# A gated linear attention and a quantised feed-forward layer on one core: small vector operations moved, the schedule reordered, waits split or filled

### What is the reference?

```python
x = x + xattn(layernorm(x), ctx, ctx, ...)      # x, ctx: 8 x 512 x 256 f32, 4 heads of 64
x = x + ffn(layernorm(x), w_gate, w_up, w_down) # 256 -> 768 -> 256

def xattn(q, k, v):                             # mLSTM in its parallel form, per batch row and head
    ig, fg = gates(concat(q, k, v))             # with biases b_igate, b_fgate
    log_D = causal(cumsum(log_sigmoid(fg)) differences) + ig
    m = max(log_D, -1);  D = exp(log_D - m)
    C = (q @ k.T / 8) * D
    h = C / (max(|sum(C)|, exp(-m)) + 1e-6) @ v
    return layernorm_per_head(h) * (1 + ln_weight)

def ffn(x):                                     # act_qdq: 16-bit integers, one scale for the whole tensor
    x = act_qdq(x)
    up, gate = act_qdq(x @ Wu.T), act_qdq(x @ Wg.T)   # weights in 4 bits, blocks of 32
    gate = act_qdq(gate * qdq_u16(sigmoid(gate)))
    return act_qdq(gate * up) @ Wd.T
```

### What does the change do?

Attention: the negated means are made by VectorE in operations with one input, and the shift of each norm (mean times 1/std) is made by GpSimd right behind its power; the power of the first norm is taken for groups of rows. Gate biases are added on ScalarE while the gate row leaves PSUM, and VectorE reads gates, row maxima and states from PSUM. The low weight halves are made by GpSimd from weights that are already scaled. The order and the lags of the steps are new on all engines.

Feed-forward: ScalarE makes the x integers of blocks 1 to 7; the first gate integers come in three pieces, the first output integers in two halves on two engines; TensorE runs filler matmuls ahead of the gate and the down stage; the last row's results and stores go by chunk.

```diff
@@ GpSimd
-            def ln1_rstd(r):
-                pool.wait_ge(s["ln1_var"], r + 1)
-                pool.tensor_tensor(out=rs1[:, r, :], in0=v1[:, r, :], in1=mhalf[:, 0:NC], op=ALU.pow)\
-                    .then_inc(s["ln1_rstd"], 1)
+            def ln1_rstd(i):
+                rows = LN1_ROWS[i]          # (0:1, 1:2, 2:4, 4:8)
...
+                pool.tensor_tensor(out=rs, in0=v, in1=mhalf[:, 0:n * NC], op=ALU.pow).then_inc(s["ln1_rstd"], 1)
+                pool.wait_ge(s["ln1_rstd"], i + 1)
+                pool.tensor_tensor(out=nm, in0=m, in1=rs, op=ALU.mult).then_inc(s["ln1_nm"], 1)
+            def weight_low(w):
+                cols, _ = blocks_of(w)
+                pool.wait_ge(s["w_high"], w + 1)
+                pool.tensor_tensor(out=w_lo[:, cols], in0=w_nat[:, cols], in1=w_hi[:, cols], op=ALU.subtract)\
+                    .then_inc(s["w_split"], 1)
             def head_rstd(r):
                 pool.wait_ge(s["norm_var"], r + 1)
...
+                cp.link(pool.tensor_tensor(out=g, in0=t6.rearrange("p a b -> p (a b)"), in1=mhalf, op=ALU.pow))
+                pool.tensor_tensor(out=m, in0=half, in1=g, op=ALU.mult).then_inc(s["norm_rstd"], 1)
             def ln2_rstd(r):
                 pool.wait_ge(s["ln2_var"], r + 1)
+                wait(pool, "ln2_out", r - 1)
                 pool.tensor_tensor(out=rs2[:, r % 2, :], in0=v2[:, r % 2, :], in1=mhalf[:, 0:NC], op=ALU.pow)\
                     .then_inc(s["ln2_rstd"], 1)
+                pool.wait_ge(s["ln2_rstd"], r + 1)
+                pool.tensor_tensor(out=nm2[:, r % 2, :], in0=mean2[:, r % 2, :], in1=rs2[:, r % 2, :], op=ALU.mult)\
+                    .then_inc(s["ln2_nm"], 1)
             def step(t):
-                do(head_rstd, t - 3)
-                do(ln1_rstd, t)
-                do(ln2_rstd, t - 4)
-                do(heads, t - 3)
-                do(mask, t - 1, 0)
-                do(weigh_keys, t - 1)
-                do(mask, t - 1, 1)
...
+                do(mask, t, 0)
+                do(weigh_keys, t)
+                do(mask, t, 1)
+                do(head_rstd, t - 1)
+                do(ln2_rstd, t - 2)
+                do(heads, t - 1)
@@ ScalarE
             def gates_row(r):
-                nc.scalar.activation(g_row, psum[:, G, 0:P], ACT.Copy).then_inc(s["gates_row"], 1)
+                nc.scalar.activation(g_row, psum[:, G, 0:P], ACT.Identity, bias=bias_col)\
+                    .then_inc(s["gates_row"], 1)
             def states_out(r):
-                nc.scalar.activation(state[r % 2].rearrange("p c k v -> p (c k v)"), psum[:, I0, 0:3 * KH * VA],
+                nc.scalar.activation(state[r % 2][:, 0].rearrange("p k v -> p (k v)"), psum[:, I0, 0:KH * VA],
                                      ACT.Copy).then_inc(s["state_sb"], 1)
+            def x_integers(b):
+                act.wait_ge(s["xscale_ready"], 1)
+                wait(act, "xs_ready", b - 1)
+                nc.scalar.activation(x16[:, b % 2], x2T[:, b], ACT.Copy, scale=col(3)).then_inc(s["x16_ready"], 1)
+            for b in range(1, 5):
+                x_integers(b)
+            for t in range(3):
+                evacuate(0, t, "mm_gate", "gate_out")
+                x_integers(5 + t)
+            with act.Fori(1, B) as tb:
@@ TensorE
+            def keep_busy(n):
+                for _ in range(n):
+                    nc.tensor.matmul(psum[:, 6, :], wgT[:, 0, 0, 0:P], wgT[:, 0, 0, 0:S], start=True, stop=True)
             pe.sem_inc(s["gate_out"], 3)
+            keep_busy(14)
...
+            pe.wait_ge(s["o_max"], B)
+            keep_busy(12)
@@ VectorE, attention
-            def ln1_nm(r):
-            def norm_shift(r):
-            def ln2_nm(r):
-                dve.wait_ge(s["ln2_rstd"], r + 1)
-                wait(dve, "ln2_out", r - 1)
-                V.scalar_tensor_tensor(nm2[:, r % 2, :], mv2[:, r % 2, :, 0], -1.0, rs2[:, r % 2, :],
-                                       ALU.mult, ALU.mult).then_inc(s["ln2_nm"], 1)
-            def weight_low(w):
...
+                V.tensor_scalar(mean2[:, r % 2, :], mv2[:, r % 2, :, 0], -1.0, None, ALU.mult)
             def gates(r):
                 dve.wait_ge(s["gates_tr"], r + 1)
...
+                f = gate_ps[:, :, NH:2 * NH]
+                V.tensor_reduce(nabs, f.unsqueeze(3), AX, ALU.max, apply_absolute_value=True)\
+                    .then_inc(s["nabs_ready"], 1)
             def arguments(r):
-                cn.link(V.tensor_copy(me.rearrange("p a b -> p (a b)"), psum[:, G, 0:2 * NC * NH]))
-                own, ends = me[:, 0, :], me[:, 1, :]
+                own, ends = psum[:, G, 0:NC * NH], psum[:, G, NC * NH:2 * NC * NH]
+                cn.mark(V.tensor_copy(me, ends))
             def step(t):
-                do(recurrence, t - 3)
-                do(ln2_stats, t - 5)
-                do(gates, t - 2)
-                do(norm_shift, t - 4)
-                do(largest, t - 6)
-                do(ln2_nm, t - 5)
-                do(log_forget, t - 2)
...
+                do(probs, t - 1, 0)
+                do(ln2_stats, t - 3)
+                do(recurrence, t - 1)
+                do(gates, t)
+                do(largest, t - 4)
+                do(log_forget, t)
+                do(probs, t - 1, 1)
...
@@ VectorE, feed-forward
-            with dve.Fori(0, B // 2) as i:          # two blocks at a time: x integers, high, low
...
+            V.tensor_scalar(x16[:, 0], x2T[:, 0], col(3), QMAX, ALU.mult, ALU.min).then_inc(s["xfirst_ready"], 1)
+            x_split(0)
+            for b in range(1, 5):
+                x_split(b)
+            for t in range(3):
+                gate_extremes(0, t)
+                x_split(5 + t)
+            with dve.Fori(1, B) as tb:
...
-            V.tensor_scalar(gq[:, 0, :], gu[:, 0, :], col(15), QMAX, ALU.mult, ALU.min)\
-                .then_inc(s["gq_ready"], 1)
+            first_gates16(0)                        # a third of the row each
...
+            first_gates16(1)
+            first_gates16(2)
...
+            V.tensor_scalar(o16[:, 0, BW // 2:BW], gu[:, 0, BW // 2:BW], col(45), QMAX, ALU.mult, ALU.min)\
+                .then_inc(s["o_half"], 1)
...
-            for p in range(2):
-                result(B // 2 - 1, p)
+            result(B // 2 - 1, 0)
+            for c in range(NC):
+                dve.wait_ge(s["last_mm"], c + 1)
+                V.scalar_tensor_tensor(y_buf[1][:, c, :], psum[:, 2 + c, 0:H], col(48),
+                                       h_back_buf[1][:, c, :], ALU.mult, ALU.add).then_inc(s["last_out"], 1)
```

More of the change, by code:

```diff
@@ L130, in attention_ffn @@
         em = at.take(NC, NH)
-        me = at.take(2, NC * NH)
+        me = at.take(NC * NH)
         args = at.take(ARGS)
@@ L144, in attention_ffn @@
         mv1 = at.take(B, NC, 2)
-        v1, rs1, nm1 = (at.take(B, NC) for _ in range(3))
+        v1, mean1, rs1, nm1 = (at.take(B, NC) for _ in range(4))
         mv2 = at.take(2, NC, 2)
-        v2, rs2, nm2 = (at.take(2, NC) for _ in range(3))
+        v2, mean2, rs2, nm2 = (at.take(2, NC) for _ in range(4))
         t1, t2, t3, t4, t5, t6 = (at.take(NC, NH) for _ in range(6))
@@ L156, in attention_ffn @@
         pick = at.take(3, NH)
-        scan_top, a_scale, a_bias = (at.take(2)[:, 0:1] for _ in range(3))
+        scan_top, a_scale, a_bias, gate_bias, bias_col = (at.take(2)[:, 0:1] for _ in range(5))
         misc = Space(GQ_AT + KH * B * S, XS_AT)
@@ L237, in link, with blocks_of @@
                 self.wait()
+        n1 = FT * H // WBLOCK
+        def blocks_of(w):
+            return (slice(w * FT * H, (w + 1) * FT * H), slice(w * n1, (w + 1) * n1))
         def values(t):
@@ L242, in values, with ln1_group @@
             return v.rearrange("p a (j d) -> p a j d", j=HP)
+        LN1_ROWS = (slice(0, 1), slice(1, 2), slice(2, 4), slice(4, B))
+        def ln1_group(r):
+            return next(i for i, rows in enumerate(LN1_ROWS) if rows.start <= r < rows.stop)
         def by_head(t):
@@ L337, in _ @@
                     fetch(2 * i + p + 2, p)
-            for p in range(2):
-                store_y(B - 2 + p, p)
-            for p in range(2):
-                sp.wait_ge(y_stored[p], 16 * (B // 2) + 16)
+            store_y(B - 2, 0)
+            for c in range(NC):
+                sp.wait_ge(s["last_out"], c + 1)
+                sp.dma_start(out[B - 1, c * P:(c + 1) * P, :], y_buf[1][:, c, :]).then_inc(y_stored[1], 16)
+            sp.wait_ge(y_stored[0], 16 * (B // 2) + 16)
+            sp.wait_ge(y_stored[1], 16 * (B // 2 - 1 + NC) + 16)
         @block.gpsimd
@@ L459, in _, with weight_high @@
             act.preload_act_table_set("natural_log_exp_and_others")
[L461 to L467, removed]
+            def weight_high(w):
+                cols, _ = blocks_of(w)
+                act.wait_ge(s["w_values"], w + 1)
+                nc.scalar.activation(w_hi[:, cols], w_nat[:, cols], ACT.Copy).then_inc(s["w_high"], 1)
             def weights_out(n):
```

(141 more changed lines are left out.)

300 lines of the change are left out of this document (139 added, 161 removed).

### What does the profiler show before the change?

How to read it: one execution, slowest core, us unless ns; L and a number is a source line. 1 busy time by engine, 2 the same in 40 slices (tenths; PEclk the granted TensorE clock), 3 DMA queues, 4 the chain that set the end, 5 groups by cost and what they waited for, 6 DMA issues and landing times.

```text
span 543.8 us, 8698 instructions
## 1 busy us (share of the span) xinstructions
PE 393.7 (72%) x3017; PEld 295.0 (54%) x3017; DVE 425.4 (78%) x871; ACT 248.9 (46%) x302; POOL 136.2 (25%) x104
## 2 busy tenths in 40 slices
PE   1466989797989898655599997898950000099996
PEld 1365979697989787644244443343420000088885
DVE  1299698989787878964799997999999999755451
ACT  0332634353535544227234333999995542352400
POOL 2214074848465566754000000000000000000000
PEclk9957676778677877757699999899995555599999
DMA  6910010202112010111000000000000000223452
GB/s 212 349 49 2 0 42 1 78 1 79 51 29 66 15 40 1 40 39 40 0 0 0 0 0 1 1 0 0 0 0 0 0 0 0 79 71 115 124 155 77
DMA packets 27662, 23.88 MB, mean 44 GB/s; under 512 B 1128, under 2 KB 27368, under 8 KB 27632
## 3 DMA queue, kind: packets, MB, share of 16 engines
q1 hardware_dynamic: 27632, 23.49, 14.0%
HBM read 15.10 MB, written 8.39 MB: 43 GB/s over the span
## 4 chain that ended last, share of the span: by engine, by line
issue 18%; PE 16%; DVE 11%; ACT 7%; POOL 2%; DVEq 1%; ACTq 1%; POOLq 0%
PE psum L953 12%; PE psum L918 4%; DVE arena L1308 3%; DVE arena L1307 3%; ACT arena L604 2%; ACT arena L642 2%; ACT arena L632 2%; DVE arena L1378 1%; DVE arena L1366 1%; POOL arena L408 1%; DVE arena L1372 1%; ACT arena L673 1%; DVE arena L1208 0%; POOL arena L421 0%; POOL arena L445 0%
## 5 line engine op out<-in xcount | busy, mean ns | idle before, releaser
L918 PE MATMUL psum<-arena 128*128 x576 | 129.7, 387 | 14.8 <-ACT arena L604 7.6
L953 PE MATMUL psum<-arena 128*128 128x256 f16 x576 | 64.5, 276 | 71.2 <-DVE arena L1448 71.2
L918 PEld LDWEIGHTS psum<-arena 128*128 128x128 f16 x576 | 57.3, 99 | 87.0 <-issue 23.5
L953 PEld LDWEIGHTS psum<-arena 128*128 128x128 f16 x576 | 57.0, 99 | 78.9 <-issue 71.7
L604 ACT ACTIVATE arena<-psum 128x1024 f32 (+1 forms) x48 | 48.8, 1018 | 45.4 <-PE psum L918 45.4
L445 POOL PARTITION_ALL_REDUCE arena<-arena x4 | 2.4, 612 | 212.1 <-DVE arena L1402 77.1
L852 PE MATMUL psum<-arena 128*128 128x65 f32 x256 | 45.9, 338 | 1.6 <-DVE arena L1113 1.0
L852 PEld LDWEIGHTS psum<-arena 128*128 128x128 f32 x256 | 42.7, 252 | 3.9 <-issue 1.8
L394 POOL TENSOR_SCALAR_AFFINE_SELECT arena<-arena 128x1024 f32<-128x1024 f32 x16 | 22.3, 1397 | 72.8 <-ACT arena L534 72.8
L673 ACT ACTIVATE arena<-arena 128x3072 int16 x8 | 22.6, 2852 | 36.3 <-DVE arena L1450 21.0
L1460 DVE SCALAR_TENSOR_TENSOR arena<-psum,arena 128x512 f32<-128x512 f32 x16 | 12.0, 751 | 33.0 <-PE psum L953 33.0
(11 more groups left out here) (184 smaller groups left out, 780.0 us busy)
## 6 DMA issues: line engine op xcount, KB each, us to landing
arena<-in_x SPq DMA_DIRECT2D x8, 512.0 KB, 8.0
arena<-in_ctx SPq DMA_DIRECT2D x16, 256.0 KB, 4.0
h_rows<-arena SPq DMA_DIRECT2D x8, 512.0 KB, 3.2
arena<-h_rows SPq DMA_DIRECT2D x8, 512.0 KB, 4.4
out_y<-arena SPq DMA_DIRECT2D x8, 512.0 KB, 3.2
arena<-in_L_ffn_w_gate SPq DMA_DIRECT2D x1, 768.0 KB, 9.6
arena<-in_L_ffn_w_up SPq DMA_DIRECT2D x1, 768.0 KB, 10.2
arena<-in_L_ffn_w_down SPq DMA_DIRECT2D x1, 768.0 KB, 8.7
```

The lines of the kernel that those rows point to most:

```text
L918: last = nc.tensor.matmul(psum[:, m, :], wT[:, wp, k, m * P:(m + 1) * P], xs[:, xp, k, ds(tb * S, S)], start=n == 0, stop=n == 3 * KH - 1)
L953: last = nc.tensor.matmul(psum[:, 2 * p + half, (c % 2) * H:(c % 2 + 1) * H], os_[:, 2 * p + op, t * S + c * P:t * S + (c + 1) * P], wdT[: ...
```

### How long did it take before?

| what | value |
|---|---|
| time, median of 3 runs (lowest to highest) | 548.05 us (545.63 to 550.37) |
| the profiled execution | 545.49 us, its span 543.8 us |
| busy in the span: TensorE, VectorE, ScalarE, GpSimd | 393.7, 425.4, 248.9, 136.2 us |
| VectorE busy in 35 to 237 us (202 us of attention) | 55.48 + 58.72 + 52.78 us |
| gate stage, 264 to 333 us: TensorE, VectorE busy | 66.96, 66.00 us |
| sigmoid and up stage, 340 to 411 us: ScalarE, VectorE busy | 66.10, 68.59 us |
| product stage, 411 to 469 us: VectorE busy | 56.54 us |
| down stage, 474.56 to 539.13 us: TensorE busy | 64.55 us |

### What did the forecast say?

The prediction took VectorE to bound attention, with VectorE and TensorE about equally full in the gate stage. It summed 15 us on attention's path and 9 us in feed-forward to 24 us, forecasting 524 us, range 506 to 541.

### Faster or slower?

New time over old: 0.963, so faster.

The changed kernel took 527.94 us (median of 4 runs, 526.17 to 529.64), the kernel before, run beside it, 549.21 us. The ratio is 0.963, with a 95% interval of 0.957 to 0.970. The change made the kernel faster by 3.7%.

What follows compares the result with a forecast made beforehand.

Steps and rivals of the forecast that it cites:

- VectorE bounds the kernel in attention; 20 us removed, 15 us of them on the path: Attention: VectorE, idle about 5 of 25.3 us per row, sets the time; the change takes 20 us off it, 15 us on the path.
- the stalled operation's 13 us: Attention: moving the four-element shift, which waits on GpSimd's long work, to GpSimd removes about 13 us from VectorE.
- The low weight halves, 6.0 us: Attention: making the low weight halves on GpSimd removes 6.0 us from VectorE, part of the 20 us.
- Slower, about 556 us, if the reordered steps wait on each other and the shifts' cost stays in another operation: Attention, strongest opposite case: 2 us more per row over eight rows, plus the shifts' cost staying; slower had chance 0.07.
- Feed-forward: 9 us forecast: Feed-forward part: sum of the gains from x integers, gate integers, output integers, fillers and last row, 9 us.
- making the x integers on ScalarE: Gate stage: takes seven of eight 0.7 us operations out, where VectorE and TensorE are about equally full; 3 us.
- The cut of the first gate integers: Feed-forward: the first row's gate integers, 1.83 us, cut in three; gain 1 us.
- halves and fillers of the down stage: Last stage: first output integers, 2.87 us, halved between two engines, 1.3 us; filler matmuls before its 576 matmuls, perhaps 2 us.
- the last row by quarters: End of feed-forward: results and stores of the last row made by quarters; gain 1.5 us.

### Why was the prediction right, and which of its steps failed?

**Sum and direction: right.** 524 us were forecast with a range of 506 to 541; the kernel took 527.9 us, 0.963 of the time before (0.957 to 0.970). That the sum came out so near is in part luck: the reason that it gives for the larger share, attention, is not what the runs showed.

**Main cause.** In the kernel before, VectorE operations with two inputs from SBUF were held up while GpSimd ran a multiplication over the heads: the shift of the second norm, four elements a partition, took 1.53 us instead of some 0.15, and ended within 0.02 us of GpSimd's operation. Right behind it stood the log of the forget gate, and TensorE waited for that log, 11.2 us over five rows of the batch. The change took away both occasions: the shift went to GpSimd, and the log reads its gate from PSUM, which leaves it one input from SBUF. Only for both together is a gain shown. On top of the new feed-forward part (0.991 of the time before) the shifts alone gave 0.982 (0.975 to 0.989), the gates from PSUM alone 0.982 (0.977 to 0.987), both 0.959 (0.953 to 0.965); with shift and log exchanged in VectorE's queue and nothing else, the log was held in the shift's place and the ratio was 0.989. Only with both did TensorE's wait for the log fall, from some 10 to 11 us to 2.2. All the other new operations of attention together added nothing that could be measured (0.959 with all of them, in the order of the kernel before). The Trainium skill, in "SBUF — State Buffer", section "Who interferes with whom", says that a VectorE instruction with two SBUF inputs contends with a GpSimd instruction that reads SBUF, and that the later one blocks until the other ends. These traces agree: in five kernels the held operation ended within 0.04 us of GpSimd's, and in the changed kernel the log, with an input in PSUM, ran inside GpSimd's multiplication in four of five rows and took 0.16 or 0.17 us. (In the kernel with the two parts alone it ended just before the multiplication began, as VectorE's bias addition ahead of it was gone too.)

**"VectorE bounds the kernel in attention; 20 us removed, 15 us of them on the path": the size was near, the reason was wrong.** The prediction saw VectorE idle for only 5 us of a row's 25.3; TensorE was idle for 1.9 us of the same row. Over five rows VectorE was busy for 102.5 of 123.6 us, TensorE for 111.7. With the shifts on GpSimd and the gates in PSUM, and nothing else of the attention change, VectorE was still busy for 102.0 us, as the stall had moved to a place where TensorE hardly waits for it, and yet the five rows took 112.1 us. The other way round, with the shifts and the low weight halves back on VectorE but the rest of the change in place, VectorE was busy for only 94.2 us, as in the changed kernel (94.7), and the five rows took 130.6 us, the kernel 538.0 us (0.986). What counted was not how much VectorE does but what stands ahead of the operation that TensorE waits for. Counting the stalled operation's 13 us as load that leaves with it was the step that failed: with the shift alone taken away, the log took 1.5 us on average in its place.

**"The low weight halves, 6.0 us": nothing measurable.** The kernel with them on GpSimd and all other new operations (0.959, old order) took as long as the one with them on VectorE and the two decisive parts (0.959). On GpSimd each took 3.1 us in place of 2.0, and in the changed kernel they held a small VectorE multiplication for 1.47, 2.97 and 2.97 us. Twice TensorE waited 2.15 us for that one: the move that was to relieve VectorE made a new wait of the same kind.

**How the 1.5 us stalls became 17 us** (0.991 less 0.959, of 548 us): in part open. In those five rows TensorE's wait for the log fell by 9.0 us (11.2 to 2.2), but shorter waits for other operations took its place, so its idle time fell by only 4.5 us (11.9 to 7.4). Its busy time fell by 7.0 us (111.7 to 104.7) for the same matmuls: the granted clock, a mean between its levels of 1.2 and 2.4 GHz, was 0.76 with the waits and 0.82 without. Busy time times granted clock is 84.9 us before, 85.3 after the full change, and 85.9 with the two parts alone. So TensorE's own work was the same, and the larger part of what the five rows gained came through the clock. That the waits lower the clock is how these traces line up (0.72 in the kernel with shifts and low halves back on VectorE, 0.73 to 0.77 in four more with 10 to 11 us of wait for the log, 0.80 and 0.82 in the two in the old order where it was 0.3 and 2.2); the changed kernel, with 0.77 and 7.0 us of waits, most of them for other operations, lies between. It was not tried by itself, and two executions of the same attention code had 0.73 and 0.76.

**"Slower, about 556 us, if the reordered steps wait on each other and the shifts' cost stays in another operation": the first half was not seen, the second was.** With the same operations the old order gave 0.959 and the new one 0.963, intervals overlapping. The order is no part of the gain that these runs show. But the shifts' cost did stay in another operation, the log, when the shifts alone went to GpSimd; reading the gates from PSUM is what kept that from happening in the changed kernel. (2 us in each of eight rows would be 564 us; how the prediction comes from there to 556 it does not say.)

**Feed-forward: 9 us forecast, 5 to 7 measured** (the part alone gave 0.991, about 5 us; the traces before and after 284.9 and 278.9 us; the eight traces with the new part 277.8 us on average). The term that failed is the gate stage: 3 us were forecast from making the x integers on ScalarE. VectorE's busy time in the stage did fall by 3 us, from 69.0 to 66.0, but without fillers the stage took 74.65 us, as before (74.65): TensorE binds it, with 24 tiles at 2.59 us each, 62 us. The 14 filler matmuls there, which the prediction did not count, gave some 0.8 us on average. The cut of the first gate integers gave 1.5 us (forecast 1), halves and fillers of the down stage together 2.6 us (forecast 3.3; without fillers the stage was 1.1 us longer, where 2 were forecast), and the last row by quarters 2.0 us (forecast 1.5).

### What carries over to other kernels?

A VectorE instruction with two SBUF inputs that takes ten times its usual time beside a long GpSimd one, and ends with it, is held up, not busy: here moving it away or exchanging it with its neighbour handed the stall to the next operation with two SBUF inputs. Find the operation behind it that another engine waits for, and clear everything of that kind up to and including it; for the log of the gate, reading one operand from PSUM was enough (0.16 or 0.17 us inside GpSimd's multiplication). A change whose parts pay only together shows little when they are tried one by one. Work that goes to GpSimd in long pieces can itself become what VectorE is held by: the low weight halves, 3.1 us each there, cost TensorE two waits of 2.15 us. Filler matmuls gave 1.1 us where TensorE stood idle anyway; ahead of work that was nearly ready they held it back by about what they saved (3.2 against 3.0 us in one pair of traces).

### What was not expected of the hardware?

The stall stays with no line; it goes to whichever operation meets GpSimd's. It was 1.53 us at the shift of the second norm, 1.55 us at the log when the two were exchanged, 2.97 us at a multiplication beside GpSimd's low halves, and 1.35 us at the shift of the first norm when the others had gone; each time it ended within 0.04 us of GpSimd's operation. Two inputs are not the whole story: with all new operations in the old order, a negation of four elements with one SBUF input took 0.82 and 0.81 us in place of 0.17 in two rows, and ended within 0.02 us of a mask operation of GpSimd. No run here says why.

TensorE's granted clock in rows of many short f32 matmuls was between 0.72 and 0.82 in these kernels for the same work, and its busy time followed it, from 118.3 to 104.7 us. A busy share of 90% there does not say that TensorE is at its bound.
